# Expert 0's tokens per tile, idle products during the routing search, and the last expert's last two steps per tile

## What was changed

Three things are changed. TensorE gets idle products (`ones` with `before` into a corner of a bank that is not in use then) in the search, before and between the compactions, before the transposes and between the first four. Expert 0's first blocks of tokens and its sums T1 and T2 are split into halves tile by tile, ScalarE copies the first product out ahead of the splits of the sums, VectorE's additions of unit 0 stand between the low halves of the last blocks, and in expert 0 the up weights of a step come ahead of its down weights. In the last expert the last two steps run through all their products of a result tile before the next tile; ScalarE multiplies the bias by the gate ahead of them, and VectorE makes the gated result in one operation, so ScalarE's scaling of the results is gone there.

```diff
@@ sequence of loads of expert 0
-                          [half for j in range(1, PAIRS - 1) for half in (("down", j), ("up", j + 1))] + [("down", PAIRS - 1)])
+                          [half for j in range(1, PAIRS - 1) for half in (("up", j + 1), ("down", j))] + [("down", PAIRS - 1)])
@@ ScalarE
+            def gated_b2():
+
+                act.wait_ge(up_done, E * PAIRS * len(PRODUCTS))
+                act.wait_ge(y_free, tile_count(E - 1, 0, TT - 1) + TT + 1)
+                for t in range(TT):
+                    done = act.activation(gath[:, t, :], b2b[:, :], ACT.Copy, scale=gate_s[:, TT + t:TT + t + 1])
+                done.then_inc(last_b2, 1)
...
-                    downs = [(owner, n, 0) for owner, n in used if sequence(owner)[n][0] == "down"]
-                    ups = iter([(owner, n, part) for owner, n in used if sequence(owner)[n][0] == "up" for part in range(3)])
+                    splits = iter([(owner, n, part) for owner, n in used for part in range(parts_of(sequence(owner)[n][0]))])
                     if unit:
-                        for owner, n, part in downs:
-                            weights_high(owner, n, part)
-                        for owner, n, part in islice(ups, 2 - len(downs)):
+                        for owner, n, part in islice(splits, 2):
                             weights_high(owner, n, part)
                         product_out(*unit)
...
             for q in range(TILES):
                 tokens_out(0, q)
-                if q == TT - 1:
-                    tokens_high(0, 0)
-                    tokens_high(0, 1)
-            for b in range(2, BLOCKS7):
+                if q < TT:
+                    columns = slice(q * P, (q + 1) * P)
+                    act.wait_ge(tok_out, q + 1)
+                    act.activation(xh[:, 0:2, :, columns], xf[:, 0, :, columns].rearrange("p (z k) n -> p z k n", z=2),
+                                   ACT.Copy).then_inc(first_hi, 1)
+            product_out(0, 0)
+            for q in range(TT):
+                columns = slice(q * P, (q + 1) * P)
+                act.wait_ge(first_sums, q + 1)
+                act.activation(xh[:, 2:4, :, columns], sums_of_tokens[:, :, :, columns], ACT.Copy).then_inc(first_hi, 1)
+            for b in (4, 5, 6):
                 tokens_high(0, b)
             weights_high(0, 2, 2)
-            product_out(0, 0)
             for k in range(4):
                 relu(0, 0, k)
             for e in range(E):
                 expert(e, e == E - 1)
-            scale(E - 1, 1)
@@ VectorE
+            def last_gated(t):
+
+                if t == 0:
+                    dve.wait_ge(last_b2, 1)
+                    dve.tensor_scalar(gtmp[:, 0:TT], gate_s[:, TT:2 * TT], y_scale[:, 0:1], None, ALU.mult).then_inc(last_gate, 1)
+                    dve.wait_ge(last_gate, 1)
+                dve.wait_ge(s_scat[t], (E - 1) * (16 * BLOCKS) + 16)
...
+                dve.scalar_tensor_tensor(yb[:, t, :], py[:, t, :], gtmp[:, t:t + 1], gath[:, t, :],
+                                         ALU.mult, ALU.add).then_inc(y_scaled, 1)
...
+            for q in range(TT):
+                tile_low(q)
+            for q in range(TT):
+                tile_sums(q)
+                if q > 0:
+                    tile_sums_low(q - 1)
             b12, b22 = xf[:, 1, 0:2, :], xf[:, 1, 2:4, :]
-            dve.tensor_tensor(b12, b22, b12, ALU.subtract).then_inc(t_sums, 1)
-            tokens_low(0, 2)
-            tokens_low(0, 3)
+            dve.tensor_tensor(b12, b22, b12, ALU.subtract).then_inc(t_sums, 3)
+            tile_sums_low(TT - 1)
             b11, b21, t2 = xf[:, 0, 0:2, :], xf[:, 0, 2:4, :], sums_of_tokens[:, 1]
...
             dve.tensor_tensor(b11, b21, t2, ALU.subtract).then_inc(t_sums, 1)
-            for b in range(4, BLOCKS7):
-                tokens_low(0, b)
+            block_low(4, 1)
+            product_sum(0, 0, 0)
+            block_low(5, 2)
+            product_sum(0, 0, 1)
+            block_low(6, 3)
+            for k in range(2, 5):
+                product_sum(0, 0, k)
+            hidden_low(0, 0, 0)
             weights_low(0, 2, 2)
+            product_sum(0, 0, 5)
+            hidden_low(0, 0, 1)
+            product_sum(0, 0, 6)
+            hidden_low(0, 0, 2)
+            hidden_low(0, 0, 3)
 
             def unit_work(e, j, others, middle, result):
 
-                if j > 0:
+                if 0 < j < PAIRS - 1:
                     others(2)
                 product_sum(e, j, 0)
...
-            unit_work(0, 0, lambda count: None, lambda: None, lambda t: None)
@@ TensorE
+            def idle_products(count):
+
+                for _ in range(count):
+                    pe.matmul(py[:, TT - 1, 0:P], ones[:, :], before[:, :], start=True, stop=True)
+
+            pe.wait_ge(consts_ready, 1)
             for n in range(ROUNDS):
...
+                idle_products(16)
+            idle_products(12)
             pe.wait_ge(mask_ready, HALVES * ROUNDS + 2)
...
+            idle_products(62)
             pe.wait_ge(mask_ready, HALVES * ROUNDS + 3)
...
+            def last_tiles(e):
+
+                for t in range(TT):
+                    for s in (STEPS - 2, STEPS - 1):
+                        for g in (t, TT + t):
+                            group(e, s, g)
+
             def expert(e, last, ahead):
-                for s in range(STEPS):
+                for s in range(STEPS - 2 if last else STEPS):
...
+            idle_products(140)
             compaction(0, 0)
+            idle_products(32)
             compaction(0, 1)
+            idle_products(88)
             for q in range(TILES):
                 transposed(0, q)
+                if q < TT - 1:
+                    idle_products(16)
             for k in (0, 3, 1, 2, 4, 5, 6):
                 product(0, 0, k)
             for e in range(E):
                 expert(e, e == E - 1, e < E - 2)
+            last_tiles(E - 1)
```

More of the change, by code:

```diff
@@ L1281, in experts_block @@
         tok_full, tok_out = sem("tokens_full"), sem("tokens_out")
+        first_sums, first_hi = sem("first_tile_sums_ready"), sem("first_token_blocks_hi_done")
         t_sums, x_hi, x_lo = sem("token_sums_ready"), sem("token_blocks_hi_done"), sem("token_blocks_lo_done")
@@ L1286, in experts_block @@
         y_full, y_free, y_scaled = sem("results_full"), sem("results_free"), sem("results_scaled")
+        last_b2, last_gate = sem("last_b2_gated"), sem("last_gate_scaled")
         wtop_ready, lanes_full, powers_ready, powers_full, scl_ready = (sem(n) for n in (
@@ L1646, in tokens_high @@
                     act.wait_ge(tok_out, e * TILES + (TT if b < 2 else TILES))
-                act.activation(xh[:, b], token_block(b), ACT.Copy).then_inc(x_hi, 1)
+                act.activation(xh[:, b], token_block(b), ACT.Copy).then_inc(first_hi if is_zero(e) else x_hi, 1)
             def scan_next(e, n):
@@ L1659, in scale @@
                                    scale=gate_s[:, tb * TT + t:tb * TT + t + 1]).then_inc(y_scaled, 1)
+            def gated_b2():
[4 more added lines that the diff above has]
+                done.then_inc(last_b2, 1)
             def expert(e, last):
                 for s in range(STEPS):
+                    if last and s == PAIRS + 2:
+                        gated_b2()
                     unit = unit_at(e, s, last)
@@ L1679, in expert @@
                                 tokens_out(e + 1, q)
-                            for owner, n, part in islice(ups, 1):
+                            for owner, n, part in islice(splits, 1):
                                 weights_high(owner, n, part)
@@ L1689, in expert @@
                             scale(e, 0)
-                        for owner, n, part in [*downs, *ups]:
+                        for owner, n, part in splits:
                             weights_high(owner, n, part)
@@ L1966, in tokens_low @@
             def tokens_low(e, b):
-                dve.wait_ge(x_hi, e * BLOCKS7 + b + 1)
+                dve.wait_ge(x_hi, (e - 1) * BLOCKS7 + b + 1)
                 dve.tensor_tensor(xl[:, b], token_block(b), xh[:, b], ALU.subtract).then_inc(x_lo, 1)
@@ L1982, in biased @@
                                          ALU.mult, ALU.add).then_inc(y_free, 1)
+            def last_gated(t):
[4 more added lines that the diff above has]
+                dve.wait_ge(s_scat[t], (E - 1) * (16 * BLOCKS) + 16)
+                if t < TT - 1:
+                    dve.wait_ge(y_full, (E * BLOCKS - 1) * (TT - 1) + t + 1)
+                else:
+                    dve.wait_ge(down_done, E * STEPS)
+                dve.scalar_tensor_tensor(yb[:, t, :], py[:, t, :], gtmp[:, t:t + 1], gath[:, t, :],
+                                         ALU.mult, ALU.add).then_inc(y_scaled, 1)
             dve.wait_ge(parts_ready, 1)
@@ L1991, in _, with tile_low, tile_sums @@
                 weights_low(0, weights, part)
-            tokens_low(0, 0)
-            tokens_low(0, 1)
-            for q in range(TT):
```

(39 more changed lines are left out.)

## The program it belongs to

```python
# x: 2 x 2048 x 512 after the attention; E = 8 experts, K = 1024 tokens each, F = 2048
xf = layernorm(x).reshape(-1, 512)
scores = softmax(xf @ router_w + router_b)
G, idx = top_k(scores.T, K)                 # per expert: its K best tokens
toks = xf[idx]                              # gathered rows
h1 = relu(einsum('ekh,ehf->ekf', toks, w1) + b1[:, None, :])
eo = einsum('ekf,efh->ekh', h1, w2) + b2[:, None, :]
contrib = (eo * G[..., None]).reshape(-1, 512)
y = zeros_like(xf).at[idx.reshape(-1)].add(contrib)   # scatter-add
out = x + tanh(g_ffn) * y
```

## The kernel as it stood

| | before |
|---|---|
| median of 3 runs | 1896.86 us (1896.51 to 1897.81) |
| the profiled execution's own time | 1898.43 us |
| its span | 1896.7 us |
| TensorE, VectorE, ScalarE, GpSimd busy | 90%, 69%, 60%, 40% of the span |
| mean granted TensorE clock | 0.949 |
| granted clock, 510 to 560 us (search, compaction) | 0.50 |
| granted clock, 570 to 590 us (tokens and first unit of expert 0) | 0.67, then 0.55 |
| granted clock, 600 to 1880 us | 1.00 |
| TensorE busy, 510 to 560 us; 600 to 710 us; 1000 to 1100 us | 26%; 91%; 99% |

### One profiled run, no edit

One profiled execution on the slowest core, in us unless ns is written; L12 is line 12 of the kernel. 1 busy time (PEld: TensorE's weight loads), 2 busy tenths in 40 slices (PEclk: granted clock), 3 DMA queues, 4 the chain that ended last, 5 costly groups with the idle time before them and its releaser, 6 DMA issues.

```text
span 1896.7 us, 27384 instructions
## 1 busy us (share of the span) xinstructions
PE 1701.0 (90%) x9898; PEld 834.7 (44%) x9898; DVE 1310.0 (69%) x2145; ACT 1143.5 (60%) x1736; POOL 758.0 (40%) x675
## 2 busy tenths in 40 slices
PE   7678888888427899999999999999999999999997
PEld 4244454444213444444444444444444444444443
DVE  4677777754567777768767676866867777685650
ACT  2276666676205775686587478558647756864550
POOL 2166666664212343345243343424324432452221
PEclk8769999998658999999999999999999999999998
DMA  4343344343303554453453455436346544524112
GB/s 162 70 107 102 120 125 123 98 154 129 130 28 105 162 177 100 111 183 91 122 185 109 100 150 173 105 91 196 95 114 166 161 100 112 183 66 120 32 13 33
DMA packets 126047, 223.08 MB, mean 118 GB/s; under 512 B 16554, under 2 KB 61994, under 8 KB 125918
## 3 DMA queue, kind: packets, MB, share of 16 engines
q1 hardware_dynamic: 111582, 187.82, 32.1%
q0 software_dynamic: 14336, 33.56, 9.3%
HBM read 174.00 MB, written 33.55 MB: 109 GB/s over the span
## 4 chain that ended last, share of the span: by engine, by line
PE 59%; ACT 6%; DVE 6%; issue 2%; POOL 0%; DMA 0%; POOLq 0%; ACTq 0%; DVEq 0%
PE p_results L2193 11%; PE p_results L2195 11%; PE p_results L2194 11%; PE p_products L2175 8%; PE p_products L2178 8%; PE p_products L2177 8%; ACT hidden_hi L1627 2%; ACT weights_scanned L128 1%; ACT hidden L1627 1%; PE p_tokens_T L2155 1%; DVE hidden_lo L1964 1%; DVE down_weights_lo L1741 1%; PE p_tokens_T L2117 1%; DVE hidden L1941 0%; DVE first_and_sixth L1934 0%
## 5 line engine op out<-in xcount | busy, mean ns | idle before, releaser
L2193 PE MATMUL p_results<-down_weights_hi,hidden_hi 128*128 128x512 f16 x1024 | 388.1, 379 | 0.0
L2195 PE MATMUL p_results<-down_weights_hi,hidden_lo 128*128 128x512 f16 x1024 | 388.1, 379 | 0.0
L2194 PE MATMUL p_results<-down_weights_lo,hidden_hi 128*128 128x512 f16 x1024 | 388.1, 379 | 0.0
L1627 ACT ACTIVATE hidden_hi<-hidden,b_scaled,relu_scale 128x512 f16<-128x512 f32 x256 | 206.6, 807 | 263.4 <-DVE hidden L1941 220.2
L2175 PE MATMUL p_products<-token_blocks_hi,up_blocks_hi 128*128 128x512 f16 x896 | 340.7, 380 | 23.2 <-ACT first_product L1615 12.5
L2177 PE MATMUL p_products<-token_blocks_lo,up_blocks_hi 128*128 128x512 f16 x896 | 340.4, 380 | 0.0
L2178 PE MATMUL p_products<-token_blocks_hi,up_blocks_lo 128*128 128x512 f16 x896 | 340.2, 380 | 0.0
L1964 DVE TENSOR_TENSOR hidden_lo<-hidden,hidden_hi 128x512 f16<-128x512 f32 x256 | 207.7, 811 | 97.2 <-ACT hidden L1627 94.7
L465 POOL TENSOR_TENSOR probs<-exps,probs 128x512 f16<-128x512 f32 x160 | 188.9, 1185 | 136.8 <-ACT probs L508 135.3
L1502 POOL DMA_INDIRECT out_rows<-results,index_scatter x64 | 114.3, 1786 | 232.6 <-ACT results L1658 216.8
L1627 ACT ACTIVATE hidden<-hidden,b_scaled,relu_scale 128x512 f32<-128x512 f32 x256 | 204.7, 800 | 0.0
(11 more groups left out here) (317 smaller groups left out, 3183.0 us busy)
## 6 DMA issues: line engine op xcount, KB each, us to landing
weights_raw<-in_w SPq DMA_DIRECT2D x128, 512.0 KB, 5.0
weights_scanned<-in_w SPq DMA_DIRECT2D x118, 512.0 KB, 4.0
x_in<-in_x SPq DMA_DIRECT2D x8, 1024.0 KB, 5.4
x_rows<-in_x SPq DMA_DIRECT2D x8, 1024.0 KB, 6.1
q_stack<-q_hi SPq DMA_DIRECT2D x64, 128.0 KB, 3.1
out_rows<-x_rows SPq DMA_DIRECT2D x8, 1024.0 KB, 4.4
normed_rows<-x_normed SPq DMA_DIRECT2D x8, 1024.0 KB, 4.4
q_stack<-q_lo SPq DMA_DIRECT2D x32, 128.0 KB, 3.0
```

Source lines behind the costliest of these rows:

```text
L1627: done = act.activation(rows_of, hid[:, k, :], ACT.Relu, scale=relu_scale[:, bass.ds(e, 1)], bias=b1s[:, bass.ds(e * FC + chunk, 1)])
L2193: pe.matmul(py[:, t, :], high[:, tok], w2h[:, at, :], start=begin, stop=False)
L2194: pe.matmul(py[:, t, :], high[:, tok], w2l[:, at, :], start=False, stop=False)
L2195: done = pe.matmul(py[:, t, :], low[:, tok], w2h[:, at, :], start=False, stop=end)
```

## Expected

VectorE's search, then gathers and tile copies bound the stretch before expert 0's first unit; at the end nothing overlaps the last four results. Terms 3 + 1 + 9 + 4 + 6 = 23 us, less 1 for late idle products: 1875 us, range 1867 to 1884.

## Timing with the edit

Change in run time: -1.1%.

The kernel after takes 1877.21 us (median of four runs, 1873.16 to 1878.14) against 1897.34 us before (also of four): a ratio of 0.9887, 95% interval 0.9875 to 0.9900, or about 20 us. The forecast was 1875 us in 1867 to 1884.

A forecast was written before the change was run, and what follows sets the result against it.

The forecast's parts named there:

- Later experts have TensorE full; they only shift: Experts after expert 0: TensorE has no free time there, so they only start earlier; no gain credited.
- First unit: Expert 0's first unit: 8 us for the 9.75 us stop of products, 1 us for products no longer at half clock.
- Search, compaction and transposes: Before expert 0: idle products raise the clock; 15 search rounds give 3 us, compaction and transposes 1 us more.
- Expert 0's steps: Expert 0's steps: up weights first, and the 3.36 us down split off the path of the last pair's sums; 4 us.
- The end: Last expert's results: three scatters go out earlier, the last starts near 1883.4 instead of 1889.63; 6 us gained.
- The rival: Clock stays at half; idle products overrun gaps by about 23 us, other gains return about 18: 1902 us, chance 0.03.

## Afterwards

### Why the time came out as forecast although two terms did not

The kernel became about 20 us faster (ratio 0.9887), and the forecast of 1875 us met it by luck, because two wrong terms nearly cancelled: 6 to 8 us too much for expert 0's first unit, and 5.7 us too little for the later experts. The largest single cause of the gain was one I had credited for expert 0 only: VectorE's low half of the last down weights (the split) no longer stands ahead of the last pair's sums. With this one condition changed in the old kernel, the profile from the search's first count to the end fell by 7.7 us (1394.18 to 1386.45) and the time by a ratio of 0.9967 (0.9954 to 0.9979), 5.7 us by the medians.

- **"Later experts have TensorE full; they only shift": wrong, and worth 5.7 us.** The old profile showed TensorE 99% busy from 1000 to 1100 us. The missing per cent was one wait in each expert: beside GpSimd's token sums VectorE's split took 3.36 us in place of 1.28, and TensorE's next product needed the sum behind it. The profile shows 0.78 us of idle time; from the start of the product before to the start of this one it is 1.16 us in place of 0.22. The change shortened the time from one expert to the next from 161.41 to 160.45 us, six times; with the condition alone changed it was 160.45 too. I had used the 3.36 us row for expert 0 only, though it stands in each of experts 0 to 6.
- **First unit, 8 us credited for the removed 9.75 us gap and 1 us for the clock: measured 1.4 us.** With only this unit's order put back, the stretch from its first product to step 0 took 24.1 us, against 21.2 to 22.4 in profiles with the new order: 1.7 to 2.9 us, not 9. This is the step that failed: I wrote that VectorE's unchanged subtractions bound the unit, and still credited most of the gap. The gap was not removed but moved: the second block product started early, and then TensorE waited 4.23 us for the low halves of T1 and T2. Over the whole unit TensorE's waits fell only from 10.9 us (9.75, 0.94, 0.25) to 8.5 us (0.78, 4.23, 0.94, 0.28, 1.48, 0.80), and all of the latter but the first end with VectorE, whose last halves now stand between the sums. After the wait of 4.23 us the next products ran at half clock, 0.43 us apart in place of 0.22: all twelve in the profile after, the first seven or eight in two other profiles with this order. With 72 idle products in that gap the twelve were at full clock and the unit was 1.4 to 2.5 us shorter, so that much of the shortfall is clock; the rest is VectorE's work.
- **Search, compaction and transposes, 4 us less 1 for idle products that run late: 2.6 us in this profile, about 3 over all.** The mechanism held: idle products raised the granted clock from 0.50 to 0.93 (510 to 560 us), a round fell from 2.23 to about 2.03 us, and 140 of them fitted into 8.16 us. From the search's first count to the unit's first product it took 67.7 to 69.1 us in five profiles with idle products, 71.4 without any in the new kernel, 71.7 in the old. The transposes gave nothing measurable: between compaction and the first product it took 19.0 to 19.9 us with idle products and 19.4 to 20.0 without, and before its last three groups of transposes TensorE waited 0.74 to 0.81 us for gathered rows.
- **Expert 0's steps, 4 us: 5.0 us, from two causes.** The last pair gave 2.0 us (113.65 to 111.68 us with that condition alone). The up weights ahead of the down weights gave the rest: with the order of the loads put back alone the stretch took 112.12 us for 108.61.
- **The end, 6 us: 5.0 to 5.7 us.** From the last product to the end it took 13.45 us before and 7.78 after; with the old end put back alone 12.83. I had read the first bias addition (1881.82) as the end of TensorE's work, but the last product starts 1.4 us later, since that addition needs the first tile only. The last scatter starts 2.0 us behind the start of the last product, for 6.4 before: 4.4 us. The rest is its landing, which varies (5.8 us from the last scatter's start to the end of the span after, 6.4 with the old end put back, 7.1 before).
- **The rival, a clock that stays at half under the idle products, did not happen.** In the search of the profile after only the first two rounds and three rounds behind a longer wait ran at half clock.

The parts, each put back or taken alone, are by the medians of the whole time 5.7 us for the last pair, 4.8 for the end, 4.1 for the order of weights, 3.7 for the idle products and 2.2 for the first unit: 20.5 us, against the 20.1 measured. Each carries an interval of about 2.5 us or more either way, so the sum shows that no large part is missing, and no more.

### What to carry to other kernels

A busy share of 99% in a loop of several rounds is worth a look: find the one wait per round, and ask which of the changed lines runs in every round, not only where the change is described. A gap is gained only up to the next engine that is late: write the slower engine's own list of work from the gap to the next fixed point and credit the difference there, not the gap. Where records of products overlap, read a wait from start to start, since the idle time shown is less than what was lost. Where TensorE waits for a known stretch before urgent products, idle products can keep the clock, and the gain is read from the spacing of the products behind it.

### What the runs showed of the hardware

An operation of VectorE that reads two tensors from SBUF was held up by GpSimd's work, while one that reads a PSUM bank was not. In the kernel before VectorE's low half of the down weights (the split) took 3.36 us with a token sum of GpSimd running from 862.65 to 865.45; where the order keeps the two apart, all 64 splits of the kernel after took 1.27 to 1.30 us. The long one ended 1.1 us after that token sum ended, as if it had waited for it. In the kernel after, VectorE's sum with an input from PSUM ran at its usual 0.69 us inside such a token sum (VectorE's and GpSimd's timelines):

```profile
853.02 2.81 POOL L1540 TENSOR_TENSOR tokens_T<-tokens_T 128x1024 f32<-128x1024 f32 x1
854.33 0.69 DVE L1948 TENSOR_TENSOR first_and_sixth<-p_products,first_product 128x512 f32<-128x512 f32 x1 [0.71 <-PE p_products L2251]
```

The Trainium skill, page "SBUF — State Buffer", section "Who interferes with whom", says that a VectorE instruction with two SBUF inputs contends with a GpSimd instruction that reads SBUF, because its second input comes through a read interface that the two share. By that rule the trace agrees: 3.36 us for 1.28, and no stretch for the sum with a PSUM input.

In the search of the kernel after the clock fell once and came back: behind a wait of 2.25 us the eight counting products of a round took 0.82 us again, and the sixteen idle products 1.91 us, until 527.64 (granted clock 0.52 from 521 to 527 us, 1.00 from 528 to 551):

```profile
520.70 0.82 PE L2187 MATMUL p_tokens_T<-carried,ones 128*128 128x96 bf16 x8 [2.25 <-DVE carried L1831]
521.32 1.91 PE L2180 MATMUL p_results<-before,ones 128*128 128x128 bf16 x16
...
527.64 0.61 PE L2187 MATMUL p_tokens_T<-carried,ones 128*128 128x96 bf16 x8 [0.23 <-DVE carried L1831]
```

The first two of these rounds took 2.32 and 2.35 us, against 2.03 at full clock and 2.24 at half clock without idle products. So idle products at half clock (1.2 GHz) cost about 0.1 us a round, since sixteen of them (1.91 us) last longer than the gap (1.42 us). Three rounds on, the clock was back; without idle products it stayed at 0.50 through the search and the compaction.
